# An earlier reload of h, a reordered slot table and rotary sums on VectorE in a residual tower

## The chip, the cores and the metric

The kernel runs on one core of one Trainium2 chip, in one launch. The time is the device time of that core in microseconds (us): the median of three runs, beside which their smallest and largest are given.

## What is computed

The input is 8 images of 256 tokens, 256 channels wide (2048 tokens in all). Five layers follow one another, the last four of them residual. Cut to what matters:

```
h = s4_kernel(x)                                   # 256 x 256 per image
h = h + gated_layer(layernorm(h))
h = h + experts_0(layernorm(h))                    # 8 experts, one per token
h = h + attention(layernorm(h))                    # 16 heads of 16, causal
h = h + experts_1(layernorm(h))                    # 8 experts with capacity, second choice, shared fallback

def experts_0(t):
    p = softmax(t @ switch_w + switch_b); e = argmax(p)
    return p[e] * (gelu(t @ w1[e] + b1[e]) @ w2[e] + b2[e])

def attention(x):
    q, k, v = x @ Wq.T, x @ Wk.T, x @ Wv.T         # split into heads
    q, k = rope(q), rope(k)                        # x * cos + x_rot * sin
    return softmax(mask(q @ k.T / 4)) @ v @ Wo.T

def experts_1(x):
    first, second = top_k(softmax(x @ rw.T + rb), 2)
    # a token goes to its first expert while that holds under 256 tokens, else to its
    # second while there is room, else through the shared pair sw1, sw2
    return gelu(x @ w1[e] + b1[e]) @ w2[e] + b2[e]
```

## The kernel before

The residual h lies in SBUF as 16 tiles of 128 tokens x 256 channels (`tower_h`; NT = 16). The program has one stage per layer. A stage is one or more blocks of code, in which each engine has its own instruction list; the engines meet through semaphores, and a block ends with a barrier of all engines. In the profiled execution the first experts (`moe0`) run from 417 to about 622 us, attention (`attn`) from there to 918, and the second experts (`moe1`) to the end.

**Experts** (`experts`, called twice). The router gives each token an expert; the tokens are sorted by expert into blocks of 128 rows, 23 blocks in moe0 and 24 in moe1. The block numbers and places follow from `dest`, the sorted position of each token: its low 7 bits (`part[:, 0]`) are the slot inside the block, the rest (`part[:, 1]`) is the block. VectorE makes `block_h` and `ids` (the token's number at its block), then `slot_h`, for each tile of tokens a 128 x 128 table of ones and zeros that says which slot each token takes: four operations over four tiles each (L1425), each followed by a signal. TensorE multiplies `slot_h` with `ids`, tile by tile, into `ids_ps` (L1586 and the next), and VectorE turns the result into row numbers: `lane_f` (L1435), `from_row` for the gathers and `to_row` for the scatters. Between the two, VectorE works out `owner`, the expert of each block (four small operations with waits between them). Then the blocks run: GpSimd gathers the rows of a block, TensorE multiplies with the weights of its expert, GpSimd scatters the result to `h_mid` in HBM (L1254). The scatters go by turns to two semaphores, `y_stored`.

SP only loads biases and late weights in this block and clears spent semaphores (L1229 to L1234), and then has nothing to do until the block's end.

**Attention** (`attention`). SP waits for the scatters and reloads h from `h_mid` in two transfers: two tiles, then fourteen (L1722). Thirteen transfers of weights for the second experts follow it on the same queue. ScalarE's queue loads the projections and, last, the rotary table (`attn_table`, L1913). GpSimd fills `v`, `qk` and the mask (L1734 ff.). VectorE makes the layer norm's statistics of the first two tiles (L1791), then of the others. TensorE waits for all three loads and for 13 signals of set-up work (`made`) and runs eight idle products (`idle_products`, L1992): a product of the mask with the identity whose result nobody reads.

Then 8 batches (images) of four steps each, four heads a step, in a pipeline over batches written out by hand: in the steps of batch b, eight pieces of batch b+1 are prepared (normalise, project, rotate, transpose; two pieces a step) and what is left of batch b-1 is finished. In a step TensorE computes scores into `attn_s_ps` (L2037) and adds the mask (L2041), VectorE takes their maximum over the keys (L1854, two operations), TensorE turns the maximum (L2049, into `attn_t_ps`), computes the shifted scores (L2060), ScalarE takes the exponential into a part of `tower_w_all` (L1940), GpSimd sets what lies in the future to zero (`hide_future`, L1763), and TensorE multiplies with v (`weigh`, L2070), turns the result back (L2079), turns the output (L2087) and projects it (L2095).

Rotation: VectorE multiplies the projected q and k of a tile (`attn_f_ps`, PSUM) with the two halves of the table into `t1` and `t2`, three operations (L1842, L1844). GpSimd adds `t1` and `t2` into `qk` in its `rope_sum`, for both tiles after the mask of step 1 (`roped` is its signal), and TensorE transposes `qk` (L2024). The last batch prepares no next one. The tail after it (`finish`) weighs, turns and projects the last step; the barrier and moe1's first transpositions follow.

## Time and profile before

| what | value |
|---|---|
| median of three runs | 1142.42 us (1140.16 to 1145.21) |
| the profiled execution: its own time | 1141.33 us |
| its span | 1139.5 us |
| TensorE busy (PE) | 955.2 us, 84% |
| VectorE busy (DVE) | 648.3 us, 57% |
| ScalarE busy (ACT) | 457.0 us, 40% |
| GpSimd busy (POOL) | 189.4 us, 17% |

All is taken from one execution, recorded by the hardware profiler. The span runs from the first to the last recorded instruction; the execution's own time is 1.8 us longer. A line number is that of the statement which issued an instruction. PEld is TensorE's loading of stationary operands, which overlaps its products. PEclk is the clock that TensorE was granted, as a share of full speed (2.4 GHz); it has one lower level, 1.2 GHz, so a stretch with 0.75 was half the time at each. "Idle before" is what an engine waited ahead of an instruction, and the name behind the arrow is what it waited for last.

### The profile page before, as it was taken

What the parts mean: (1) busy time and instruction counts of PE and PEld (TensorE: products, weight loads), DVE (VectorE), ACT (ScalarE), POOL (GpSimd) and SP (SyncE); (2) the same over time, 40 slices, a digit from 0 to 9 for tenths busy, and PEclk for the clock granted to TensorE, in tenths of its full rate; (3) what the DMA queues carried; (4) which work ended last, traced back from release to release, by engine and by line L of the source; (5) the groups of instructions that cost most, each with busy time, mean ns of one, the idle gap of its engine ahead of it and who ended that gap; (6) DMA issues with size and microseconds to landing.
All of it is one profiled execution on the core that took longest, in us unless ns stands there. A gap on an engine that the chain in (4) does not pass through costs nothing. (4 is left out here: it accounts for less than half of the span.)

```text
span 1139.5 us, 21145 instructions
## 1 busy us (share of the span) xinstructions
PE 955.2 (84%) x7856; PEld 701.3 (62%) x7856; DVE 648.3 (57%) x1256; ACT 457.0 (40%) x801; POOL 189.4 (17%) x270
## 2 busy tenths in 40 slices
PE   2069889959999985999995689989988657999997
PEld 2069757624444444999995345555555445999996
DVE  6999477689999955444431644444444255333331
ACT  1046345568888841333332133333333321333331
POOL 3600000000000001222223122221222101222221
PEclk9999989979999996999998899999999966999999
DMA  2000230001120192011111930000000071111110
GB/s 53 0 1 0 73 158 1 0 1 38 37 74 37 57 387 94 29 38 35 33 34 43 409 142 1 2 0 0 0 0 1 1 288 33 35 34 39 39 28 1
DMA packets 18657, 64.76 MB, mean 57 GB/s; under 512 B 5949, under 2 KB 10175, under 8 KB 13600
## 3 DMA queue, kind: packets, MB, share of 16 engines
q1 hardware_dynamic: 12720, 48.09, 11.0%
q0 software_dynamic: 4512, 10.46, 3.3%
q10 hardware_dynamic: 1360, 5.34, 1.2%
q8 instruction: 41, 0.67, 0.2%
q14 instruction: 24, 0.20, 0.1%
HBM read 55.39 MB, written 10.45 MB: 58 GB/s over the span
## 5 line engine op out<-in xcount | busy, mean ns | idle before, releaser
L1517 ACT ACTIVATE moe1c_hid<-moe1c_h_ps,moe1c_wa 128x128 f32<-128x128 f32 x192 | 54.9, 368 | 139.4 <-PE moe1c_h_ps L1608 139.4
L1517 ACT ACTIVATE moe0c_hid<-moe0c_h_ps,moe0c_wa 128x128 f32<-128x128 f32 x184 | 52.6, 368 | 124.4 <-PE moe0c_h_ps L1608 124.4
L1608 PEld LDWEIGHTS moe1c_h_ps<-moe1c_xt,moe1c_wa 128*128 128x128 f32 x768 | 91.7, 196 | 2.9 <-issue 1.8
L546 PE MATMUL s4b_prod<-s4b_vd,s4b_cw 128*64 128x64 f32 x1024 | 60.3, 225 | 39.4 <-DVE s4b_cw L510 39.4
L1608 PE MATMUL moe1c_h_ps<-moe1c_xt,moe1c_wa 128*128 128x128 f32 x768 | 92.1, 279 | 1.2 <-DVE moe1c_xt L1462 1.2
L1854 DVE TENSOR_REDUCE attn_qk<-attn_s_ps 128x4 f32<-128x512 f32 x64 | 58.4, 955 | 59.0 <-PE attn_s_ps L2041 59.0
L1608 PEld LDWEIGHTS moe0c_h_ps<-moe0c_xt,moe0c_wa 128*128 128x128 f32 x736 | 88.2, 197 | 2.9 <-issue 1.8
L1608 PE MATMUL moe0c_h_ps<-moe0c_xt,moe0c_wa 128*128 128x128 f32 x736 | 88.6, 280 | 1.2 <-DVE moe0c_xt L1462 1.2
L1622 PE MATMUL moe1c_y_ps<-tower_w_all,moe1c_hid 128*128 x384 | 86.7, 379 | 0.0
L546 PEld LDWEIGHTS s4b_prod<-s4b_vd,s4b_cw 128*64 128x64 f32 x1024 | 60.1, 141 | 39.8 <-issue 39.8
L1622 PE MATMUL moe0c_y_ps<-room,moe0c_hid 128*128 x368 | 83.1, 379 | 0.0
L1622 PEld LDWEIGHTS moe1c_y_ps<-tower_w_all,moe1c_hid 128*128 128x128 f32 x384 | 71.2, 190 | 8.7
L1763 POOL TENSOR_SCALAR_AFFINE_SELECT tower_w_all<-tower_w_all 128x512 f32<-128x512 f32 x64 | 39.9, 647 | 207.3 <-ACT tower_w_all L1940 207.3
L1622 PEld LDWEIGHTS moe0c_y_ps<-room,moe0c_hid 128*128 128x128 f32 x368 | 68.2, 190 | 8.4
L1940 ACT ACTIVATE tower_w_all<-attn_s_ps 128x1536 f32<-128x1536 f32 x32 | 46.4, 1451 | 47.3 <-PE attn_s_ps L2060 47.3
L1031 ACT ACTIVATE big<-big 128x2048 f32<-128x2048 f32 x32 | 60.2, 1909 | 12.7 <-DVE big L956 12.0
L1031 ACT ACTIVATE gatec_e_second<-gatec_e_second 128x2048 f32<-128x2048 f32 x32 | 60.1, 1908 | 12.2 <-DVE gatec_e_second L956 12.2
L1074 PE MATMUL gatec_s_ps<-big,gatec_diag 64*64 64x512 f32 x512 | 61.1, 618 | 4.3 <-ACT big L1031 4.3
L1074 PE MATMUL gatec_s_ps<-gatec_e_second,gatec_diag 64*64 64x512 f32 x512 | 58.6, 595 | 0.0
L1462 DVE COPY moe1c_xt<-moe1c_t_ps 128x256 f32<-128x256 f32 x24 | 10.2, 425 | 66.1 <-PE moe1c_t_ps L1597 66.1
L1251 POOL DMA_INDIRECT moe1c_x<-rows,moe_from_row x24 | 24.0, 999 | 140.9 <-DVE tower_y L1474 109.6
L1239 POOL MEMSET moe0a_ones<- 128x128 f32 x1 | 0.2, 205 | 282.8 <-POOLq L897 282.8
(454 smaller groups left out, 1752.9 us busy)
## 6 DMA issues: line engine op xcount, KB each, us to landing
tower_w_all<-f_w SPq DMA_DIRECT2D x9, 1028.0 KB, 17.4
tower_w_all<-f_w SPq DMA_DIRECT2D x9, 1024.0 KB, 22.6
big<-f_w SPq DMA_DIRECT2D x8, 1028.0 KB, 12.9
room<-f_w SPq DMA_DIRECT2D x8, 1024.0 KB, 4.7
rows<-tower_h ACTq DMA_DIRECT2D x2, 2080.0 KB, 9.7
big<-a_neg SPq DMA_DIRECT2D x1, 4096.0 KB, 17.9
tower_h<-h_mid SPq DMA_DIRECT2D x1, 1792.0 KB, 10.8
moe_b_all<-f_b SPq DMA_DIRECT2D x1, 1152.0 KB, 6.8
```

Source lines behind the costliest of these rows:

```text
L546: last = nc.tensor.matmul(prod[hf][rows, g, :], cw[:, hf, k, g, :], vd[:, hf, m, g].rearrange("p k a -> p (k a)"), start=k == 0, stop=k == 3)
L1031: nc.scalar.activation(part, part, ACT.Exp).then_inc(e_ready, 1)
L1074: last = mm(s_ps[par][to, r, cols], lhs[of], rhs[of, cols], start=start, stop=stop)
L1239: g.memset(ones[:], 1.0).then_inc(cleared, 1)
L1251: nc.gpsimd.indirect_dma_start(x[:, j % XB], None, rows, at).then_inc(x_loaded[j % XB], 16)
L1462: v.tensor_copy(xt[:, par].rearrange("p c n -> p (c n)"), t_ps[par][:, 0:DM]).then_inc(xt_ready, 1)
L1517: nc.scalar.activation(hid[:, par, m], h_ps[par][:, m], gelu, bias=wa[:, par, DC * FF + m:DC * FF + m + 1]).then_inc(hid_ready, 1)
L1608: last = mm(h_ps[par][:, m], wa[:, par, c * FF + m * P:c * FF + (m + 1) * P], xt[:, par, c], start=c == 0, stop=c == DC - 1)
L1622: last = mm(y_ps[par][:, 0:DM], hid[:, par, m], w2_all[:, bass.ds(e, 1), m].rearrange("p e d -> p (e d)"), start=m == 0, stop=m == FC - 1)
L1763: last = g.affine_select(out=own, in_=own, compare_op=ALU.is_ge, fill=0.0, base=0, pattern=[[0, 4], [1, P]], channel_multiplier=-1)
L1854: vv.tensor_reduce(qk[:, par, k, 0, a, :, DK], s_ps[:, :, cols], AX.X, ALU.max).then_inc(max_ready, 1)
L1940: nc.scalar.activation(pt[:, ub], s_ps[:, :, 0:SW], ACT.Exp, scale=DK ** -0.5).then_inc(exp_ready, 1)
```

## The change

Five parts:

- *Reload.* `experts` takes a `reload`. In moe0, SP waits inside the block for `rows_stored` and for all scatters, and issues the two transfers of h there; the semaphores for them are made outside. In attention SP waits for both, and for ScalarE's three loads, ahead of the transfers of weights.
- *Slot table* (both experts). 16 operations with one scalar per partition (the low bits as float32, `low_f`, a new small copy) take the place of the four over four tiles. TensorE's waits count in fours. The four operations for `owner` stand behind `to_row`. A wait of TensorE for `ids_ready` that another one covers is dropped.
- *Memset of qk*: from GpSimd to the front of VectorE's list.
- *Rotary sums*: GpSimd's `rope_sum` is gone; VectorE adds `t1` and `t2` of a tile right behind their three products.
- *Idle products in the last batch*: four ahead of each turning of the maximum, four more in the second step and two more in the third behind the shifted scores, and three ahead of each of the four parts of `finish`: 34 in all.

```
 experts, SP
                 for done_with in spent:
                     sp.sem_clear(done_with)
+                if reload is not None:
+                    sp.wait_ge(rows_stored, 16)
+                    for par in range(2):
+                        sp.wait_ge(y_stored[par], 16 * ((NBLK + 1 - par) // 2))
+                    for loads, ts in zip(*reload):
+                        sp.dma_start(h[:, ts], result.rearrange("(t p) d -> p t d", p=P)[:, ts]).then_inc(loads, 16)
 experts, VectorE
+                v.tensor_copy(low_f[:], part_i[:, 0]).then_inc(chain, one())
                 v.tensor_copy(part[:], part_i[:]).then_inc(parted, 1)
+                settled()
...
-                for c in range(4):
-                    ts = slice(4 * c, 4 * c + 4)
-                    v.tensor_tensor(slot_h[:, ts], spread(slot_no[:], 1, 4), spread(part[:, 0, ts], 2, P),
-                                    ALU.is_equal).then_inc(slots_ready, 1)
-                (the four operations for owner: moved behind to_row)
+                for t in range(NT):
+                    v.tensor_scalar(slot_h[:, t], slot_no[:], low_f[:, t:t + 1], None, op0=ALU.is_equal).then_inc(slots_ready, 1)
 experts, TensorE
-                        pe.wait_ge(slots_ready, t // 4 + 1)
+                        pe.wait_ge(slots_ready, t + 4)
...
-                pe.wait_ge(ids_ready, 1)
 attention, SP
-                for par in range(2):
-                    sp.wait_ge(y_stored[par], 16 * stored[par])
-                for loads, ts in zip(h_loaded, PARTS):
-                    sp.dma_start(h[:, ts], stored_rows.rearrange("(t p) d -> p t d", p=P)[:, ts]).then_inc(loads, 16)
+                for loads in h_loaded:
+                    sp.wait_ge(loads, 16)
+                sp.wait_ge(loaded, 48)
 attention, GpSimd
-                g.memset(qk[:], 0.0).then_inc(made, one())
                 g.memset(mask[:], 0.0).then_inc(made, one())
+                one()
...
-                def rope_sum(b, par, again):
-                    (for each tile k: wait for the products, add t1 and t2 into qk, signal roped)
 attention, VectorE
+                vv.memset(qk[:], 0.0).then_inc(made, 1)
                 block_stats(0)
...
-                def piece(b, par, u):
+                def piece(b, par, u, again=True):
                     if u in (1, 2):
                         k = u - 1
-                        dve.wait_ge(roped, upto(b - 1, TPB, k + 1))
...
+                        dve.wait_ge(by_dve, upto(b, 8, 3 * k + 3))
+                        if again:
+                            dve.wait_ge(max_turned, upto(4 * (b - 2) + 3))
+                        vv.tensor_tensor(qk[:, par, k].rearrange("p f a c d -> p (f a c) d")[:, :, 0:DK],
+                                         t1[:, k], t2[:, k], ALU.add).then_inc(roped, 1)
 attention, TensorE, step
                         if not last:
                             piece(b + 1, 1 - par, 2 * a)
+                        else:
+                            idle_products(f_ps[:], 4)
...
+                        if last and a == 1:
+                            idle_products(f_ps[:], 4)
+                        elif last and a == 2:
+                            idle_products(f_ps[:], 2)
```

How the change moves instructions shows at three places. The first is SP's list at the border from moe0 to attention; L1222 and L1717 are the ends and starts of blocks, and what an instruction waits for stands in brackets. Before:

```order
L1229 DMA moe_b_all<-f_b 128x2048
L1232 DMA room<-f_w 128x2048
L1234 ISA x68
L1222 UNCONDITIONAL_BRANCH
L1717 UNCONDITIONAL_BRANCH [waits barrier_Pool_Activation_PE_DVE_SP_release]
L1722 DMA tower_h<-h_mid 128x2x256 [waits y_stored1,y_stored0]
```

After:

```order
L1230 DMA moe_b_all<-f_b 128x2048
L1233 DMA room<-f_w 128x2048
L1235 ISA x68
L1241 DMA tower_h<-h_mid 128x2x256 [waits y_stored1,y_stored0,moe0s_rows_stored]
L1241 DMA tower_h<-h_mid 128x14x256
L1223 UNCONDITIONAL_BRANCH
L1721 UNCONDITIONAL_BRANCH [waits barrier_Pool_Activation_PE_DVE_SP_release]
L1727 DMA tower_w_all<-f_w 128x2056 [waits attn_loaded,h_loaded1,h_loaded0]
```

The reload has moved ahead of the barrier, and the first transfer of weights has new waits.

The second is VectorE in attention's loop, from the products of the first tile to the maximum of the scores. Before:

```order
L1840 ISA [waits attn_roped]
L1842 TENSOR_TENSOR attn_t<-attn_f_ps,attn_table 128x512 [waits attn_piece_done]
L1844 TENSOR_TENSOR attn_t<-attn_f_ps,attn_table 128x256 x2
L1852 REGISTER_ALU
L1854 TENSOR_REDUCE attn_qk<-attn_s_ps 128x4 [waits attn_scored]
```

After:

```order
L1831 TENSOR_TENSOR attn_t<-attn_f_ps,attn_table 128x512 [waits attn_piece_done]
L1833 TENSOR_TENSOR attn_t<-attn_f_ps,attn_table 128x256 x2
L1835 REGISTER_ALU
L1838 TENSOR_TENSOR attn_qk<-attn_t 128x32x16 [waits attn_max_turned,attn_by_dve]
L1846 REGISTER_ALU
L1848 TENSOR_REDUCE attn_qk<-attn_s_ps 128x4 [waits attn_scored]
```

A sum (512 elements per partition, L1838) stands between the products and the maximum, and the wait for GpSimd's last sum is gone.

The third is TensorE in the tail of attention. Before:

```order
L1992 MATMUL attn_o_ps<-attn_mask_h,tower_ident_h 128x512 x3
L2070 MATMUL attn_a_ps<-tower_w_all 32x256 x4
L2070 MATMUL attn_a_ps<-tower_w_all 32x128 x4
L2079 MATMUL attn_t_ps<-tower_ident,attn_oc 128x128 x2
L2087 MATMUL attn_o_ps<-tower_ident,tower_w_all 128x128 x4
L2095 MATMUL attn_o_ps<-attn_wo,tower_w_all 128x256 x4
```

After:

```order
L1986 MATMUL attn_o_ps<-attn_mask_h,tower_ident_h 128x512 x3
L1986 MATMUL attn_f_ps<-attn_mask_h,tower_ident_h 128x512 x3
L2064 MATMUL attn_a_ps<-tower_w_all 32x256 x4
L2064 MATMUL attn_a_ps<-tower_w_all 32x128 x4
L1986 MATMUL attn_f_ps<-attn_mask_h,tower_ident_h 128x512 x3
L2073 MATMUL attn_t_ps<-tower_ident,attn_oc 128x128 x2
L1986 MATMUL attn_f_ps<-attn_mask_h,tower_ident_h 128x512 x3
L2081 MATMUL attn_o_ps<-tower_ident,tower_w_all 128x128 x4
L1986 MATMUL attn_f_ps<-attn_mask_h,tower_ident_h 128x512 x3
L2089 MATMUL attn_o_ps<-attn_wo,tower_w_all 128x256 x4
```

Three idle products, into the bank of the pieces, stand ahead of each of the four parts of the tail.

## Rows read from the trace of the kernel before

**Rows 1.** Timeline at the border: start, us, engine, line, tile, count, [idle before].

```profile
616.91 0.98 POOL L1254 DMA_INDIRECT h_mid<-tower_y,moe_to_row  x1 [2.47 <-DVE tower_y L1474]
...
622.02 0.89 SPq L1722 DMA_DIRECT2D tower_h<-h_mid  x2
...
622.12 1.80 POOL L1734 MEMSET tower_w_all<- 128x2048 f32 x1 [4.23 <-POOLq L1222]
...
623.87 3.51 POOL L1735 MEMSET attn_qk<- 128x4096 f32 x1
...
624.83 0.75 DVE L1791 BATCH_NORM_STATS2 attn_six<-tower_h 128x6 f32<-128x256 f32 x2 [8.70 <-DMA tower_h<-h_mid]
...
631.47 3.48 PE L1992 MATMUL attn_s_ps<-attn_mask_h,tower_ident_h 128*128 128x512 bf16 x8 [16.42 <-DMA attn_table<-rope]
```

**Rows 2.** Transfers issued from 610 to 650: queue, count, size, us to landing.

```profile
tower_h<-h_mid SPq DMA_DIRECT2D x1, 1792.0 KB, 10.8
...
h_mid<-tower_y,moe_to_row POOLq DMA_INDIRECT x2, 2.1
...
attn_table<-rope ACTq DMA_DIRECT2D x1, 32.0 KB, 8.1
```

**Rows 3.** Stretches: us, busy of PE, PEld, DVE, ACT, POOL, PEclk, DMA.

```profile
845.00:877.00 32.00, 29.04 (x284) 17.36 (x284) 14.24 (x27) 11.35 (x17) 7.50 (x10) 1.00 0.00 0
877.00:910.00 33.00, 23.52 (x264) 13.70 (x264) 9.95 (x18) 9.68 (x15) 6.13 (x10) 0.95 0.00 1
910.00:918.00 8.00, 5.39 (x15) 3.50 (x16) 1.24 (x4) 0.80 (x2) 0.10 (x1) 0.57 0.00 0
918.00:930.00 12.00, 9.33 (x104) 7.46 (x104) 7.80 (x31) 6.88 (x15) 0.40 (x7) 0.86 0.88 324
```

**Rows 4.** Waits of TensorE, 640 to 918: us in total, times, longest.

```profile
PE attn_f_ps L2024 <- POOL attn_qk L1754: 3.6, 7, 0.6
```

**Rows 5.** Timeline of one batch in attention's steady part.

```profile
723.15 1.23 POOL L1763 TENSOR_SCALAR_AFFINE_SELECT tower_w_all<-tower_w_all 128x512 f32<-128x512 f32 x2 [6.03 <-ACT tower_w_all L1940]
...
724.03 0.75 DVE L1844 TENSOR_TENSOR attn_t<-attn_f_ps,attn_table 128x256 f32<-128x256 f32 x2
...
725.05 1.82 DVE L1854 TENSOR_REDUCE attn_qk<-attn_s_ps 128x4 f32<-128x512 f32 x2 [0.27 <-PE attn_s_ps L2041]
...
727.55 0.38 PE L2049 MATMUL attn_t_ps<-tower_ident,attn_qk 128*128 128x128 f32 x2
...
734.43 1.82 DVE L1854 TENSOR_REDUCE attn_qk<-attn_s_ps 128x4 f32<-128x512 f32 x2 [3.50 <-PE attn_s_ps L2041]
...
735.73 0.63 PE L2024 MATMUL attn_f_ps<-tower_ident,attn_qk 128*128 128x128 f32 x4 [0.55 <-POOL attn_qk L1754]
...
737.06 0.38 PE L2049 MATMUL attn_t_ps<-tower_ident,attn_qk 128*128 128x128 f32 x2
```

**Rows 6.** Groups of VectorE's instructions: busy, mean ns of one, idle before.

```profile
L984 DVE TENSOR_TENSOR room<-room 128x512 f32<-128x512 f32 x4 | 2.8, 692 | 0.1
...
L774 DVE TENSOR_SCALAR gatea_acc<-gatea_xpad,gate_early_taps 128x256 f32<-128x256 f32 x32 | 9.1, 349 | 24.3 <-ACT gatea_xpad L699 24.3
```

**Rows 7.** Timeline of TensorE in the last batch and the tail.

```profile
887.88 0.44 PE L2049 MATMUL attn_t_ps<-tower_ident,attn_qk 128*128 128x128 f32 x2 [1.13 <-DVE attn_qk L1854]
...
898.71 1.13 PE L2095 MATMUL attn_o_ps<-attn_wo,tower_w_all 128*128 128x256 f32 x4
...
906.31 0.82 PE L1992 MATMUL attn_o_ps<-attn_mask_h,tower_ident_h 128*128 128x512 bf16 x3 [0.36 <-DVE tower_h L1869]
...
908.91 0.86 PE L2070 MATMUL attn_a_ps<-tower_w_all 128*32 128x256 f32 x16 [1.78 <-POOL tower_w_all L1763]
...
913.12 3.78 PE L2095 MATMUL attn_o_ps<-attn_wo,tower_w_all 128*128 128x256 f32 x8 [0.68 <-ACT tower_w_all L1951]
```

**Rows 8.** Timeline of VectorE at the slot table of the first experts.

```profile
434.86 2.49 DVE L1425 TENSOR_TENSOR moe0a_slot_h<-tower_slot_no,moe0a_part 128x512 bf16<-128x512 bf16 x4
...
438.28 0.17 DVE L1435 COPY moe0a_lane_f<-moe0a_a_ps 128x23 f32<-128x23 f32 x1
```

More of the change, by code:

```diff
@@ L1130, in experts @@
 def experts(nc, h_all, ident, tables, stage, rw, rb, router_loaded, capacity, groups, w1, w2, b2, gelu,
[L1131 removed]
+            rows, result, y, y_stored, spent, w1_early=None, w2_early=None, reload=None):
     NBLK = NTOK // P + groups - 1
@@ L1656, in attention @@
         stats_made = sem("stats_made")
-        PARTS = (slice(0, TPB), slice(TPB, NT))
-        h_loaded = [sem(f"h_loaded{i}") for i in range(2)]
         wqkv = sb("wqkv", [P, DC, 3 * DM])
@@ L1769, in step @@
                         hide_future(b, a)
-                        if not last and a == 1:
-                            rope_sum(b + 1, 1 - par, not first)
-                def pieces(b, par):
-                    rope_sum(b, par, False)
-                batches(pool, pieces, step, lambda b: None)
+                batches(pool, lambda b, par: None, step, lambda b: None)
             @block.vector
@@ L1892, in step @@
                         if not last:
-                            piece(b + 1, 1 - par, 2 * a)
-                            piece(b + 1, 1 - par, 2 * a + 1)
+                            piece(b + 1, 1 - par, 2 * a, not first)
+                            piece(b + 1, 1 - par, 2 * a + 1, not first)
                 def finish(b):
```

39 lines of the change are left out of this document (19 added, 20 removed).

## The prediction

> **What bounds the kernel now.** The last line of the program is far from the change, so I read by stage. First the border between the first experts' block and attention, in the timeline [rows 1] and the list of transfers [rows 2]. The last scatter of the experts is issued at 616.91, and a scatter lands 2.1 us later, at about 619.0. Yet the reload of h is only issued at 622.02: GpSimd closes the block, and the 4.23 us ahead of its first memset are put down to its own queue at the block's end. Then TensorE does nothing until 631.47. It has waited 16.42 us, at the end for the rotary table, whose transfer needed 8.1 us for 32 KB; it is the last of three small loads of ScalarE's queue that run beside the 1792 KB of the reload (10.8 us). So this border ends with a transfer, not with VectorE: VectorE's first statistics stand at 624.83, long before.
>
> Second, attention's steady part. TensorE is busy for 29.04 of 32 us there at the full granted clock [rows 3], so what it waits for counts. One of its waits is for GpSimd's rotary sum: seven times, 3.6 us in all [rows 4]. In the batch of [rows 5], TensorE's transposition of the rotated q and k (L2024, at 735.73) waits 0.55 us for it.
>
> Third, the end of attention. With no next batch to prepare, TensorE's share falls to 23.52 of 33 us [rows 3], and the granted clock falls with it: 0.95 in 877 to 910, 0.57 in 910 to 918, 0.86 in 918 to 930. Each of these is a mixture of the two levels 2.4 and 1.2 GHz, so half clock rules for 2 x 0.05 x 33 = 3.3 us, 2 x 0.43 x 8 = 6.9 us and 2 x 0.14 x 12 = 3.4 us.
>
> **The change part by part.** The sum is made against the profiled execution, 1141.33 us (span 1139.5); the median of the three runs, 1142.42, is 1.1 us above it.
>
> *The reload.* SP now waits for the scatters inside the experts' block and issues at about 619.1 and not at 622.02: 2.9 us earlier. Behind that wait SP has only the end of the block. It gets there at about 620.0 (the two issues took 0.89 us), still ahead of the 621.8 or so at which GpSimd closes the block, so the barrier should not move [rows 1]. TensorE does not gain 2.9 us, because its own wait ends with the table and not with the reload. ScalarE's three loads are still issued after the barrier. They gain only in that part of the reload is out of their way: I estimate that, with the two streams sharing evenly, what the reload has left when they start is a bit less than what the three loads need, and only the tail of the table runs alone. I take 0.7 us, with bounds 0 (no relief) and 2.9 (the loads gain all that the reload does). SP's new waits for the reload and the loads hold back thirteen transfers of weights for the second experts, which start at about 918 [rows 3]; nobody else is behind them.
>
> *The memset of qk* (128x4096) leaves GpSimd, where it took 3.51 us, and stands first on VectorE. No row shows such a memset there. A plain pass of VectorE (L984: 512 elements in 0.692 us, of which I put some 0.15 down to its start, so some 1.06 ns an element) gives 4.4 us [rows 6]; half of that, 2.2 us, would be a pass at two elements a turn. I take the worse. VectorE starts at 622.1, so its statistics start at about 626.5 where they started at 624.83, and the scale would be ready 1.7 us later than before. The cover is the table, which lands at about 630.7, and then the eight idle products (3.48 us) that TensorE runs before it needs the normalised rows [rows 1]. Cost nothing; without that cover, up to 1.7 us.
>
> *Rotary sums.* Sixteen sums leave GpSimd and follow their products on VectorE. L984 is the nearest row, both inputs in SBUF, 512 elements: 0.692 us [rows 6]. What they free: TensorE's wait for them, 0.55 us in six batches; the seventh, the first batch's, I leave out, since it returns as a wait for the maximum. The next wait in line is for the row maximum, at 737.06: the maximum (734.43 + 1.82) is there at 736.25, so TensorE can come 0.55 earlier without meeting it [rows 5]. Gain 6 x 0.55 = 3.3 us. What they cost: the sum of tile 0 stands between the products (end 724.78) and the next maximum (start 725.05). It starts at about 724.9 and pushes the maximum to 725.5 and its end to 727.3. TensorE asks for it at 727.55, when its own products are through [rows 5]. So it fits with 0.2 us to spare and costs nothing; each tenth beyond that costs 7 x 0.1 us. The sum of tile 1 stands before an idle stretch of 3.5 us (idle ahead of the maximum at 734.43). Bounds of this part: a gain of 3.6 and a loss of 7 x 0.5 less the gain, that is 0.
>
> *Idle products in the last batch.* 34 products of the kind of L1992: four in each of the four steps, four and two more in the second and third, and four times three in the tail. Three took 0.82 us at full clock, eight took 3.48 at half: 0.21 to 0.27 against 0.43 us each [rows 1, 7]. Four make 0.85 us and stand where TensorE waits 1.13 us for the maximum, the four and two more at its waits for the exponential, three where it waits 1.78 for the mask [rows 7]: at full clock I take all but about 0.2 us to be covered. If they keep the clock at full level as the next batch's pieces do in the batches before (1.00 in 845 to 877), the half-clock stretches go. The third step's projection then takes 1.13 and not twice that, but four idle products stand ahead of it: 0.3 us. In 910 to 918 the last projection (3.78 us for eight, against 1.13 for four at full clock) shrinks by 1.7, the turning before it by 0.5: 2.2 us. In 918 to 930 the 3.4 us at half clock shrink by half, 1.7, as TensorE's transpositions are what the next block waits for there. Sum 4.2 us, bounds 6.8 (half of all 13.6 us) and a loss of 7 (34 x 0.21, none covered).
>
> *The masks of the experts.* Four operations over 512 elements (2.49 us) become sixteen over 128 with a scalar for each partition [rows 8]. The nearest row is L774: one such scalar, 256 f32 elements, 0.349 us [rows 6]. Its fixed part is over 0.2 us whatever the rate, less some 0.09 overlap between neighbours, so sixteen take 16 x 0.16 = 2.6 to 16 x 0.2 = 3.2 us, about what the four took or up to 0.7 more; a copy of the low bits adds 0.1. But the four operations for the owners no longer stand ahead of the slot numbers: they fill most of the time from the last mask (434.86 + 2.49 = 437.35) to 438.28, 0.9 us, of which TensorE's last products take about half anyway. Per block a gain between 0.5 and a loss of 0.6; I take 0.25, so 0.5 us for both. The owners are late by as much, but their first reader is done long before the gathered rows arrive.
>
> Sum: 0.7 + 3.3 + 4.2 + 0.5 = 8.7, so 1141.33 - 8.7 = **1132.6**; with the runs' median as the base it is 1133.7. I predict 1133.
>
> **The rivals.** *The clock falls all the same.* TensorE's work in the tail stays scattered: waits of 1.13 to 1.78 us, of which the idle products fill 0.6 to 0.85. If half clock comes at 910 as before, the groups of three at 0.43 each outgrow their gaps by some 1.3 us and the 4.2 are gone: 1141.33 - 4.5 + 1.3 = 1138. For it: the clock fell in stretches of moderate load, 23.52 of 33 us. Against it: 34 x 0.21 brings that to over 29, as in the batches before.
>
> *VectorE and GpSimd get in each other's way.* GpSimd's mask of the future runs from 723.15 to 724.38, the sum from about 724.9: no overlap, 0.5 us apart [rows 5]. If they do meet, the sum waits for up to one select of the two (0.62 us), the maximum comes 0.4 too late and 7 x 0.4 = 2.8 us of the 3.3 are lost: 1136. The page "SBUF — State Buffer" of the Trainium skill (Who interferes with whom) speaks for this case: it says that a VectorE instruction with two inputs in SBUF contends with a GpSimd instruction that reads SBUF, and the sum is one where the products, with one input in PSUM, were not. The rows of before cannot show it for this pair.
>
> *The idle products land on the path* (the side of slower). Place: the last batch and the tail. The gap of 1.13 us is the point: four products fit at 0.21 each (0.85) and not at 0.43 (1.72). If the clock is already low when the batch starts, or the waits move, nothing is covered, and 7 us come on top of the other parts' 4.5: 1141.33 - 4.5 + 7 = 1144.
>
> *That the change does not do what it says* I can nearly exclude: the order has the sums on VectorE and the reload ahead of the block's end.
>
> **How the numbers follow.** Forecast 0.58, clock falls 0.24 (1138), VectorE and GpSimd meet 0.10 (1136), products on the path 0.08 (1144). Within the forecast the open terms are the reload (0 to 2.9), the masks (a gain of 1 to a loss of 1.2) and the clock (up to 2.6 more): 1129 to 1136. The range for 8 in 10 takes in the second and third case as well, 1129 to 1139. Under 0.5%, which is 5.7 us and about what a measurement of this kernel can tell from no change, lie times from 1136.7 to 1148.1. Faster: 0.93 of the forecast, a quarter of the second case, most of the third: 0.66. Slower: 0.03. The same: 0.31.
>
> **What would show it.** Right: the reload is issued near 619 while GpSimd's first memset of attention stays near 622; TensorE starts attention 0.5 to 1.5 us earlier; no wait of L2024's successor for a sum; the step of a batch shorter by about 0.5 us; granted clock 1.00 from 877 on to the end of the first transpositions of the second experts. Wrong: a first memset much later than 622 (the reload holds the block), waits for the maximum that grow in steps with a next batch, a granted clock below 0.9 in the last 8 us of attention, or slot numbers that come later in both experts' blocks.

## The result, and the profile after

The changed kernel took 1128.85 us, the median of five runs (1124.83 to 1130.45), against 1142.42 before: a ratio of 0.9879, with a 95% interval of 0.9861 to 0.9897. That is 13.6 us faster. The forecast was 1133, with a range from 1129 to 1139: the direction is right, the size is short by 4 us, and the time lies just outside the range. Six more runs (the first experiment) gave 1127.88 and 0.9891.

The profiled execution of the changed kernel took 1124.83 us (span 1123.1), which is 4.0 us below its median; that of before lay 1.1 below. So the traces differ by 16.4 us and the medians by 13.6. The starts of instructions that both programs have tell where the 16.4 us are:

| mark (start of the instruction) | before, us | after, us | gain in the stretch that ends at the mark, us |
|---|---|---|---|
| `dest` of the first experts (nothing is changed ahead of it) | 432.73 | 431.28 | 1.45 |
| second group of 32 products of the first experts | 452.18 | 448.70 | 2.03 |
| last scatter of the first experts | 616.91 | 613.43 | 0 |
| TensorE's first idle product in attention | 631.47 | 626.50 | 1.49 |
| first scores of the last batch | 877.31 | 868.82 | 3.52 |
| first transposition of the second experts | 917.94 | 906.64 | 2.81 |
| first product with `moe1a_hot` | 931.81 | 918.84 | 1.67 |
| second group of 32 products of the second experts | 961.02 | 944.63 | 3.42 |
| end | 1139.5 | 1123.1 | 0 |

The first 1.45 us are chance, ahead of any changed instruction: at 79 us the changed kernel still lies 1.1 us behind, and it gains some 2.6 where, in the stretch from 150 to 175, the granted clock happened to be higher (before, then after):

```profile
150.00:175.00 25.00, 20.79 (x88) 14.71 (x86) 21.17 (x67) 13.31 (x20) 0.00 (x0) 0.80 0.10 41
```

```profile
150.00:175.00 25.00, 20.79 (x98) 14.98 (x97) 23.82 (x74) 14.68 (x21) 0.00 (x0) 0.93 0.14 60
```

Over the fourteen profiles of this study, `part_i` of the first experts, behind the same code in all of them, starts anywhere from 430.67 to 434.12. So the total of a single profile carries some 3 us of this chance. A stretch at an undisturbed clock repeats far better: from the second group of products to the last scatter of the first experts both kernels need 164.73 us.

**The border** [rows 1, 2]. Timeline and transfers of the changed kernel:

```profile
613.43 0.98 POOL L1261 DMA_INDIRECT h_mid<-tower_y,moe_to_row  x1 [2.47 <-DVE tower_y L1481]
615.60 0.89 SPq L1241 DMA_DIRECT2D tower_h<-h_mid  x2
618.57 1.80 POOL L1736 MEMSET tower_w_all<- 128x2048 f32 x1 [4.15 <-POOLq L1223]
...
620.06 3.47 DVE L1812 MEMSET attn_qk<- 128x4096 f32 x1 [7.40 <-issue]
...
626.13 0.16 DVE L1809 TENSOR_TENSOR attn_rstd<-attn_rstd,attn_sum_ 128x2 f32<-128x2 f32 x1
...
626.50 3.58 PE L1986 MATMUL attn_s_ps<-attn_mask_h,tower_ident_h 128*128 128x512 bf16 x8 [14.93 <-DMA attn_table<-rope]
...
626.65 0.74 DVE L1823 TENSOR_SCALAR attn_xn<-tower_h,attn_mean,attn_rstd 128x256 f32<-128x256 f32 x2 [0.36 <-DMA attn_table<-rope]
...
629.88 0.63 PE L2002 MATMUL attn_f_ps<-tower_ident,attn_xn 128*128 128x128 f32 x4
```

```profile
tower_h<-h_mid SPq DMA_DIRECT2D x1, 1792.0 KB, 8.5
attn_wqkv<-w_qkv ACTq DMA_DIRECT2D x1, 768.0 KB, 6.8
...
attn_table<-rope ACTq DMA_DIRECT2D x1, 32.0 KB, 6.6
```

The reload is issued 2.17 us behind the last scatter, where it was 5.11; GpSimd's first memset stands 5.14 us behind it, where it was 5.21, so the barrier has not moved. The table needs 6.6 us and not 8.1, and TensorE starts 13.07 us behind the last scatter and not 14.56. VectorE's `rstd` is through at 626.29, 0.2 us ahead of TensorE's start. The normalised rows (`attn_xn`) then wait for the table too and are through at 627.39, and TensorE asks for them at 629.88, behind its idle products: of the cover of the memset some 2.5 us are left.

**Attention's steady part** [rows 3 to 5]. One batch of the changed kernel:

```profile
717.60 1.22 POOL L1757 TENSOR_SCALAR_AFFINE_SELECT tower_w_all<-tower_w_all 128x512 f32<-128x512 f32 x2 [6.03 <-ACT tower_w_all L1934]
...
719.26 0.69 DVE L1838 TENSOR_TENSOR attn_qk<-attn_t 128x512 f32<-128x512 f32 x1
...
719.87 1.82 DVE L1848 TENSOR_REDUCE attn_qk<-attn_s_ps 128x4 f32<-128x512 f32 x2
...
722.00 0.38 PE L2043 MATMUL attn_t_ps<-tower_ident,attn_qk 128*128 128x128 f32 x2
...
728.88 1.82 DVE L1848 TENSOR_REDUCE attn_qk<-attn_s_ps 128x4 f32<-128x512 f32 x2 [2.77 <-PE attn_s_ps L2035]
...
729.56 0.66 PE L2018 MATMUL attn_f_ps<-tower_ident,attn_qk 128*128 128x128 f32 x4
```

The sum takes 0.69 us, ends as the maximum starts (the two overlap by 0.08 us), and the maximum is there at 721.69, 0.3 us before TensorE asks for it. The transposition of the rotated rows (729.56) waits for nothing. Six batches are 0.59 us shorter each: 3.52 us.

**The tail** [rows 3, 7]. Three stretches of the changed kernel, and TensorE's last products of attention:

```profile
868.50:901.50 33.00, 28.66 (x295) 15.46 (x296) 9.95 (x18) 9.90 (x15) 6.10 (x10) 1.00 0.01 1
901.00:906.00 5.00, 4.56 (x22) 2.62 (x20) 0.87 (x3) 0.69 (x2) 0.00 (x0) 1.00 0.02 3
906.00:918.00 12.00, 7.71 (x104) 5.87 (x104) 8.94 (x35) 7.75 (x15) 0.49 (x7) 0.94 0.87 298
```

```profile
903.59 1.99 PE L2089 MATMUL attn_o_ps<-attn_wo,tower_w_all 128*128 128x256 f32 x8
```

TensorE is busy for 28.66 of 33 us, the clock is 1.00 up to 906, and the eight last products take 1.99 us and not 3.78. The last batch and the tail are 2.81 us shorter and the transpositions behind them 1.67.

**The experts**, from the row numbers to the first products, in the second block, before and after:

```profile
946.79 4.44 PE L1628 MATMUL moe1a_l_ps<-moe1a_slot_h,tower_ones_h 128*128 128x512 bf16 x10
...
948.79 1.62 POOL L1251 DMA_INDIRECT moe1c_x<-rows,moe_from_row  x1 [30.39 <-DVE moe_from_row L1437]
949.06 1.23 DVE L1452 COPY moe1c_wa<-tower_w_all 128x2056 f32 x1 [0.80 <-DVE moe_to_row L1441]
...
952.75 0.69 PE L1597 MATMUL moe1c_t_ps<-tower_ident,moe1c_xn 128*128 128x128 f32 x2 [1.52 <-DVE moe1c_xn L1456]
...
954.05 6.15 PE L1608 MATMUL moe1c_h_ps<-moe1c_xt,moe1c_wa 128*128 128x128 f32 x32 [0.61 <-DVE moe1c_xt L1462]
```

```profile
934.90 0.18 DVE L1441 SCALAR_TENSOR_TENSOR moe_to_row<-moe1a_lane_f,moe1a_row_f 128x24 int32<-128x24 f32 x1
...
935.61 1.02 POOL L1258 DMA_INDIRECT moe1c_x<-rows,moe_from_row  x1 [28.53 <-DVE moe_from_row L1437]
...
936.94 1.50 POOL L1258 DMA_INDIRECT moe1c_x<-rows,moe_from_row  x1 [0.30 <-issue]
937.09 1.23 DVE L1459 COPY moe1c_wa<-tower_w_all 128x2056 f32 x1 [0.81 <-DVE moe_owner L1449]
...
938.95 0.44 PE L1604 MATMUL moe1c_t_ps<-tower_ident,moe1c_xn 128*128 128x128 f32 x2 [1.00 <-DVE moe1c_xn L1463]
...
939.99 3.81 PE L1615 MATMUL moe1c_h_ps<-moe1c_xt,moe1c_wa 128*128 128x128 f32 x32 [0.61 <-DVE moe1c_xt L1469]
```

Here is what the forecast did not have. VectorE's copy of the first expert's weights needs to know the owner. Before, it starts 0.27 us behind the first gather and runs beside it, and the gather's issue takes 1.62 us; it ends 0.12 us after the copy. After, the owners are worked out later, the copy starts later, the first gather takes 1.02 us, and the second gather is the one that meets the copy (1.50). TensorE then waits 1.00 us and not 1.52 behind its idle products, and its first 32 products run at full clock: 3.81 us and not 6.15. In the first block the gather goes from 1.81 to 1.23 us and the products from 6.39 to 5.23. The row numbers themselves (from `part_i` to the end of `to_row`) come only 0.14 and 0.21 us sooner in the two blocks.

That the copy holds up the gather shows beyond these two: in all fourteen profiles, every gather that was still being issued when a copy ended was itself through 0.12 to 0.14 us behind it (1.41 to 1.82 us), and all others took 0.94 to 1.23 (six of these ended within the first 0.2 us of a copy).

The granted clock of the second block (column PEclk), before and after, from the idle products, or the moment in them at which it rose, into the first products:

```profile
946.79:958.90 12.11, 9.98 (x39) 6.50 (x38) 4.95 (x12) 1.06 (x4) 4.49 (x4) 0.50 0.18 44
```

```profile
937.14:943.80 6.66, 5.05 (x40) 4.21 (x38) 3.58 (x5) 1.14 (x4) 3.77 (x3) 1.00 0.32 80
```

Before, the ten idle products and most of the first 32 products run at half clock. After, the clock rises during the idle products and stays up.

### The profile page after: what moved, and what is told of

Read it like the earlier page. It is cut to its first block and busy times, and to the rows that moved or that the text cites. A ratio compares the mean times of both kernels' runs of the same rounds, so it can differ in the third digit from the quotient of the medians.

```text
span 1123.1 us, 21212 instructions
## 1 busy us (share of the span) xinstructions
PE 950.2 (85%) x7888; PEld 695.6 (62%) x7890; DVE 659.7 (59%) x1299; ACT 456.5 (41%) x801; POOL 167.0 (15%) x253
## 5 line engine op out<-in xcount | busy, mean ns | idle before, releaser
L1615 PEld LDWEIGHTS moe1c_h_ps<-moe1c_xt,moe1c_wa 128*128 128x128 f32 x768 | 89.4, 192 | 2.8 <-issue 1.6
L1615 PE MATMUL moe1c_h_ps<-moe1c_xt,moe1c_wa 128*128 128x128 f32 x768 | 89.8, 275 | 1.2 <-DVE moe1c_xt L1469 1.2
L1469 DVE COPY moe0c_xt<-moe0c_t_ps 128x256 f32<-128x256 f32 x23 | 9.8, 425 | 61.0 <-PE moe0c_t_ps L1604 61.0
```

Source lines behind the costliest of these rows:

```text
L1469: v.tensor_copy(xt[:, par].rearrange("p c n -> p (c n)"), t_ps[par][:, 0:DM]).then_inc(xt_ready, 1)
L1615: last = mm(h_ps[par][:, m], wa[:, par, c * FF + m * P:c * FF + (m + 1) * P], xt[:, par, c], start=c == 0, stop=c == DC - 1)
```

## Experiments

The base is the changed kernel unless another is named. Times are medians; ratios go to the kernel before on the same chip. The runs were made on several chips, on which the kernel before took 1141.73 to 1142.42 us, so where medians and ratios differ, the ratios count; from start to "next" means from the first of an expert block's first 32 products to the second group of 32 (some 0.83 us more than these products take by themselves).

| run | us | ratio, 95% interval | first gather's issue, blocks 1 and 2 | start to next, blocks 1 and 2 |
|---|---|---|---|---|
| before | 1142.42 | 1 | 1.81, 1.62 | 7.22, 6.97 |
| changed kernel | 1128.85 | 0.9879 (0.9861 to 0.9897) | 1.23, 1.02 | 6.05, 4.64 |
| changed kernel again | 1127.88 | 0.9891 (0.9871 to 0.9912) | 1.23, 1.02 | 6.13, 4.64 |
| no idle products in the last batch | 1132.0 | 0.9930 (0.9907 to 0.9953) | 1.23, 1.02 | 4.64, 4.64 |
| owners first | 1132.5 | 0.9928 (0.9910 to 0.9945) | 1.82, 1.62 | 7.12, 6.24 |
| four slot operations | 1126.89 | 0.9879 (0.9862 to 0.9897) | 1.23, 1.02 | 6.18, 4.64 |
| slot table and owners as before | 1134.22 | 0.9926 (0.9907 to 0.9945) | 1.82, 1.63 | 7.15, 6.27 |
| sums on GpSimd | 1134.24 | 0.9935 (0.9917 to 0.9953) | 1.23, 1.02 | 7.57, 4.63 |
| reload late | 1131.05 | 0.9897 (0.9879 to 0.9915) | 1.23, 1.02 | 7.51, 4.64 |
| no wait for the loads | 1148.11 | 1.0054 (1.0037 to 1.0071) | 1.23, 1.02 | 7.48, 4.64 |
| before, owners alone moved | 1139.77 | 0.9965 (0.9951 to 0.9979) | 1.23, 1.02 | 6.20, 4.64 |
| owners first, 14 idle products | 1127.57 | 0.9870 (0.9853 to 0.9888) | 1.82, 1.63 | 4.64, 4.64 |
| four slot operations, warm start | 1127.52 | 0.9872 (0.9853 to 0.9890) | 1.23, 1.02 | 4.64, 4.64 |
| the same, 14 idle products | 1121.96 | 0.9842 (0.9819 to 0.9864) | 1.23, 1.02 | 4.64, 4.64 |

### The changed kernel again

> The changed kernel once more, unaltered. Theory 1 (part of the profiled gain is chance of the clock): the profiled execution of the changed kernel was 4.0 us below its own median, and 1.4 us of its gain lie before 417 us, where nothing was changed. The stages that don't depend on the clock come out the same: 0.59 us a batch in attention, first gather of the experts issued in 1.0 to 1.3 us, last scatter to first idle product of attention 13.1 us. The first 32 products of the experts (5.23 us in the first block, 3.81 in the second, against 6.39 and 6.15 before) differ from these by a microsecond or more in at least one block. Theory 2 (the clock in the experts comes back earlier because of the change): 5.2 and 3.8 us again, within 0.2. Time 1126 to 1131 by the first, 1125 by the second.

A second profile with the same code: 6.13 and 4.64 us from start to next, as in the first (6.05, 4.64). So the second theory holds for the products, while the time is the one that the first had named (1126 to 1131; the six runs lie between 1125.31 and 1132.47). Two profiles do not exclude chance, however, and the table shows it: in the first block the changed kernel, this run, no idle products, sums on GpSimd and no wait all execute the same code, and need 6.05, 6.13, 4.64, 7.57 and 7.48 us from start to next. In the second block they need 4.64, 4.64, 4.64, 4.63 and 4.64.

### No idle products in the last batch

```
 step:   - else: idle_products(f_ps[:], 4)
         - if last and a == 1: idle_products(f_ps[:], 4)
         - elif last and a == 2: idle_products(f_ps[:], 2)
 finish: - idle_products(f_ps[:], 3)      (four times)
```

> The changed kernel without the 34 idle products in attention's last batch and tail. Prediction's theory: the granted clock falls near the end of attention as before, the last eight projections take 3.8 us and not 2.0, the second experts' transpositions run partly at half clock; loss 4.2 us, so a ratio to the changed kernel of about 1.004, and about 1133 us. Rival (the gain of 4.5 us there is chance of the clock): the tail shows a clock near 1.00 without them as well, and the loss is under 1 us. A further question: the second experts' first 32 products, 3.81 us with the idle products; if the tail's clock carries over to them they take about 6 us here, if not they may come out at either value.

1132.0, so 4.1 us lost by the medians, and the tail is as before: granted clock 0.50 in its last 5 us and 3.78 us for the eight products.

```profile
904.00:909.00 5.00, 4.07 (x10) 2.52 (x8) 0.22 (x1) 0.59 (x1) 0.00 (x0) 0.50 0.00 0
909.00:921.00 12.00, 9.78 (x104) 7.77 (x104) 7.34 (x28) 6.66 (x14) 0.49 (x7) 0.78 0.77 294
```

The second experts' first products still take 4.64 us to the next, so the tail's clock does not carry over to them.

### Owners first, and the slot table in four operations

One run puts the owners back and keeps the sixteen operations, one keeps the owners' new place with four operations, one undoes both:

```
 owners first:     - (four operations for owner behind to_row)
                   + (the same, behind the sixteen operations of the slot table)
 four operations:  - 16 x v.tensor_scalar(slot_h[:, t], slot_no[:], low_f[:, t:t + 1], ...)
                   + 4 x v.tensor_tensor(slot_h[:, ts], spread(slot_no[:], 1, 4), spread(part[:, 0, ts], 2, P), ...)
                   - v.tensor_copy(low_f[:], part_i[:, 0])
```

> The changed kernel with the four operations for the owners back between the slot table and the row numbers; the sixteen operations of the slot table stay. Theory 1 (the first gather was slowed by the copy of the first expert's weights on VectorE, which the owners' operations now hold back): the copy starts about 1.2 us behind the row numbers and runs beside GpSimd's first gather, whose issue takes 1.6 to 1.8 us again in place of 1.0 to 1.3; the row numbers come about 0.7 us later; the first transposition of the experts some 1.0 to 1.3 us later in each block, 2 to 2.6 us in all, so 1131 us. Rival (the order of the owners matters only by VectorE's time): 0.5 to 0.7 us in each block and the gather's issue stays at 1.0 to 1.3.

> The changed kernel with the slot table in four operations again (and without the copy of the low bits); the owners stay behind the row numbers. Theory 1 (the sixteen operations cost as much as the four, the gain in the experts comes from the owners' new place): the row numbers come 0.1 to 0.3 us earlier than in the changed kernel, the first gather's issue stays at 1.0 to 1.3 us, time within 1 us of the changed kernel's. Rival (the sixteen operations are what brings the 2 to 3 us of each router): 2 us or more slower in each block, about 1133 us.

> The changed kernel with the slot table and the owners both as before (four operations, owners ahead of the row numbers). Theory 1 (0.15 us of VectorE's time and 0.55 us of an undisturbed first gather in each block; the rest of the 5.4 us that the two routers gained in the profile is chance of the clock): the first gather's issue takes 1.6 to 1.8 us; 1.4 us slower than the changed kernel in all, about 1130 us, with the products of the first block of experts anywhere between 3.8 and 6.4 us. Rival (all 5.4 us come from these parts): 1134 us, with 6.2 to 6.4 us for these products in both blocks.

Owners first costs 4.6 us by the medians, 1132.5 against 1127.88 on the same chip, twice what was expected. The row numbers come 0.5 us later in each block, the first gather's issue is back at 1.82 and 1.62, and the first products slow down in both blocks. The trace of the second block:

```profile
937.28 4.07 PE L1634 MATMUL moe1a_l_ps<-moe1a_slot_h,tower_ones_h 128*128 128x512 bf16 x10
...
939.27 1.62 POOL L1258 DMA_INDIRECT moe1c_x<-rows,moe_from_row  x1 [29.07 <-DVE moe_from_row L1444]
939.54 1.23 DVE L1459 COPY moe1c_wa<-tower_w_all 128x2056 f32 x1 [0.80 <-DVE moe_to_row L1448]
...
943.26 0.44 PE L1604 MATMUL moe1c_t_ps<-tower_ident,moe1c_xn 128*128 128x128 f32 x2 [1.91 <-DVE moe1c_xn L1463]
...
944.30 5.41 PE L1615 MATMUL moe1c_h_ps<-moe1c_xt,moe1c_wa 128*128 128x128 f32 x32 [0.61 <-DVE moe1c_xt L1469]
```

Its granted clock, from the end of the idle products to the first products, and in the first 3.3 us of these:

```profile
941.34:944.20 2.86, 0.44 (x3) 0.20 (x2) 0.84 (x2) 0.00 (x0) 2.25 (x3) 1.00 0.38 100
944.30:947.60 3.30, 3.30 (x15) 3.30 (x16) 1.55 (x2) 0.00 (x0) 0.36 (x1) 0.50 0.30 69
```

TensorE stands still for 1.91 us behind its idle products; the clock, which had risen, falls again, and the products need 5.41 us for what takes 3.81 at full clock. The four operations, on the other hand, cost nothing: 1126.89. From `part_i` to the end of `to_row` they need 5.61 and 5.67 us in the two blocks, the sixteen 5.88 and 5.94. So the sixteen operations lose 0.27 us a block, and the gain in the experts comes from the new place of the owners. Undoing both gives 1134.22, as the rival expected (1134) and not the first theory (1130). Its products took 6.32 and 5.44 us, of which only the first lies in the rival's 6.2 to 6.4. The match of the time is in part luck: the profile lies 10 us above that of the changed kernel, and only 4.6 of these are in the two expert blocks; 1.9 lie ahead of them, and 2.5 are a half-clock stretch at 881 to 888 in attention.

### Sums on GpSimd

```
 - (VectorE) vv.tensor_tensor(qk[...], t1[:, k], t2[:, k], ALU.add).then_inc(roped, 1)
 + (GpSimd)  rope_sum as before, behind the mask of step 1
```

> The changed kernel with the rotary sums back on GpSimd (the memset of qk stays on VectorE). Prediction's theory: TensorE waits for the sum again, 0.55 us in six batches, each batch 0.59 us longer, 3.5 us in all, so about 1132 us. Rival (the sums on VectorE cost somewhere else what they save, in the waits for the maximum): the loss is under 2 us.

TensorE waits for the sum again, as often and as long as in [rows 4], and each of six batches is 0.59 us longer; the rival falls.

```profile
PE attn_f_ps L2025 <- POOL attn_qk L1757: 3.6, 7, 0.6
```

The time is 1134.24, some 6 us above the changed kernel. The trace accounts for 3.6 of these in the loop; another 2.2 stand at attention's start in this profile (54.2 us from TensorE's first idle product to the second batch, 52.0 in the changed kernel), where the clock was at half from 653.6 to 657, and whether that belongs to the edit stays open.

### Reload late, and no wait for the loads

```
 reload late:  the two transfers of h back in attention, with the weights right behind them
 no wait:      - for loads in h_loaded: sp.wait_ge(loads, 16)
               - sp.wait_ge(loaded, 48)
```

> The changed kernel with the reload of h back at attention's start, behind the barrier, and the transfers of weights right behind it. Theory 1 (ScalarE's three loads share the transfer engines with the reload, and land earlier by as much of it as is out of the way): last scatter to TensorE's first idle product 14.6 us again in place of 13.1, 1.5 us lost, about 1130 us. Rival (the border gained because VectorE's and GpSimd's set-up work was shared out anew): the first idle product stays at 13.1 us behind the last scatter.

> The changed kernel, but SP does not wait for the reload and ScalarE's three loads ahead of the transfers of weights. Theory 1 (the wait is needed: without it the weights stand beside the three loads as the reload did before): the rotary table lands 1 us or more later, TensorE's first idple product stands 14 us or more behind the last scatter in place of 13.1, 1 us or more lost. Rival (the wait has no effect, since the weights come behind the reload on their queue and the three loads are then nearly through): 13.1 us again.

With the reload late, TensorE's first idle product stands 14.22 us behind the last scatter (630.53 less 616.31) and not 13.07; the table needs 7.7 us, the reload 10.9. The direction of the first theory holds, with 1.2 us for its 1.5. The second profile of the changed kernel has 13.50 here, so the size is sure to half a microsecond only; and the times (ratios 0.9897 against 0.9879 and 0.9891) do not separate the two kernels.

Without the wait the loss is not 1 us but 20: 1148.11. From the last scatter to TensorE's first idle product it takes 31.81 us (648.92 less 617.11), and the time from there to the second experts is as in the changed kernel (280.03 against 280.14).

```profile
attn_wqkv<-w_qkv ACTq DMA_DIRECT2D x1, 768.0 KB, 11.7
attn_wo<-w_o ACTq DMA_DIRECT2D x1, 256.0 KB, 16.5
...
attn_table<-rope ACTq DMA_DIRECT2D x1, 32.0 KB, 25.4
```

```profile
648.92 3.53 PE L1983 MATMUL attn_s_ps<-attn_mask_h,tower_ident_h 128*128 128x512 bf16 x8 [33.68 <-DMA attn_table<-rope]
```

A table of 32 KB lands 25.4 us after its issue, because 13 MB of weights stand beside it. Before the change the weights stood right behind the reload on its queue, which ran until after the table had landed (at 631.5, the reload at about 633), and so never met it. The moved reload ends early, and only the new wait keeps the weights away.

### The owners alone, and a shorter standstill

```
 before, owners alone moved:   the four operations for owner behind to_row, in the kernel before
 owners first, 14 idle:        - for _ in range(10):  + for _ in range(14):   (mm(l_ps, ones_h, slot_h))
```

> The kernel before with one edit: the four operations for the owners stand behind the row numbers. Theory 1 (their place sets when the copy of the first expert's weights starts, hence the first gather's issue and then the clock of the first products): first gather's issue 1.23 us in the first block of experts and 1.02 in the second (1.81 and 1.62 in the kernel before), row numbers 0.4 to 0.5 us earlier, and the second block's first 32 products reach the next ones after 4.6 us, not 7.0; 4 to 5 us in all, so about 1137.5 us. Rival (the clock there comes from the idle products or another part of the change): about 2.3 us from VectorE and the gather, 1139.7 us, with 6 to 7 us for these products in both blocks.

> The kernel with the owners back ahead of the row numbers and sixteen slot operations (1132.5 us), with 14 idle products in place of 10 between the slot table and the first transposition of the experts. Theory 1 (what the clock does at the first 32 products follows from how long TensorE stands still after the idle products): the gap ahead of the first transposition falls from 1.9 to under 1 us in the second block and from 2.6 to about 1.3 in the first; the first 32 products of the second block reach the next ones after 4.6 us in place of 6.2, while the first gather's issue stays at 1.6 to 1.8 us; 1.6 us or more gained. Rival (the clock is late because the gather is late, whatever TensorE does in between): 6.2 us again, no gain.

The first run moves the owners and nothing else. The gather and the products do what the first theory said (1.23 and 1.02; 6.20 and 4.64), and the two stretches from `part_i` to the second group of products are 2.3 and 3.8 us shorter in the profile. Yet the median is only 2.3 us below the kernel before, which the rival had named (4.0 by the ratio; the eleven runs lie between 1134.78 and 1140.78), since attention, which this edit does not touch, was 3.1 us longer in the profile and the transpositions behind it 1.5, at a lower clock (0.5 at 653 to 660, 895 to 899 and 912 to 926). Whether that is chance or follows from the shift stays open.

The second run leaves owners and gather in their slow form and only adds four idle products a block:

```profile
935.65 4.62 PE L1634 MATMUL moe1a_l_ps<-moe1a_slot_h,tower_ones_h 128*128 128x512 bf16 x14
937.64 1.63 POOL L1258 DMA_INDIRECT moe1c_x<-rows,moe_from_row  x1 [29.09 <-DVE moe_from_row L1444]
...
941.54 0.44 PE L1604 MATMUL moe1c_t_ps<-tower_ident,moe1c_xn 128*128 128x128 f32 x2 [1.27 <-DVE moe1c_xn L1463]
...
942.59 3.81 PE L1615 MATMUL moe1c_h_ps<-moe1c_xt,moe1c_wa 128*128 128x128 f32 x32 [0.61 <-DVE moe1c_xt L1469]
```

The standstill falls from 1.91 to 1.27 us (in the first block from 2.64 to 0.22), the products take 3.81 us in both blocks, and the time falls by 4.9 us to 1127.57 (0.9870 against 0.9928). So a late gather does not slow the first products by itself: what TensorE does ahead of them decides. Which part of that does is not shown, since four more idle products both lengthen its work and shorten its standstill.

The granted clock at the 28 starts of a block in the fourteen profiles took three courses. In fifteen it rose ahead of the first 32 products and stayed up, behind standstills of 0.06 to 1.27 us. In nine it rose and fell again by the first few of these products, behind standstills of 1.49 to 2.64 us; the second block of owners first and of both as before are among them. In four it had not risen when the products began: in the second block of the kernel before (standstill 1.52 us) and in the first with the sums on GpSimd, the reload late and no wait (0.6 to 0.7 us, 7.5 us to the next). So in the second block of the kernel before, the slow products do not follow from the standstill alone. With 14 idle products the clock stayed up in all four starts.

Whatever the course, the place of the owners tells with ten idle products: from `part_i` to the second group of products the nine profiles with the owners behind the row numbers need 15.5 to 18.9 us in the first block and 15.1 to 15.8 in the second, the three with the owners first 19.2 to 19.5 and 18.0 to 18.9.

### A faster version

```
 attention, TensorE:
 - pe.wait_ge(loaded, 48); pe.wait_ge(made, 13); idle_products(s_ps[:, 0], 8)
 + 24 x mm(s_ps[:, 0], ident_h[:], spread(ident_h[:], 1, 4), start=True, stop=True, ...)
 + pe.wait_ge(loaded, 48); pe.wait_ge(made, 13)
 experts: slot table in four operations; in the second version 14 idle products for 10
```

> A version meant to beat the changed kernel: slot table in four operations (1126.9 us), and at attention's start 24 idle products of the identity with itself, ahead of TensorE's waits for the loads, in place of 8 of the mask behind them. Theory 1 (the eight products, 3.5 us at half clock, stand on the path behind the rotary table, which they only follow because the mask and the loads are waited for first): the first real transposition comes 2.5 to 3 us earlier, at about 13.5 us behind the last scatter in place of 16.5, at full clock; 1124 us. Rival (the granted clock falls again in the wait for the loads and the first pieces run at half clock): the gain is under 1 us.

> The version before this one, with 14 idle products in place of 10 ahead of the first transposition of both blocks of experts. Theory 1 (a shorter gap keeps the clock up): the first block's first 32 products reach the next ones after 4.6 us, where they took 4.6 to 7.6 in the runs with the owners behind the row numbers; 1 to 2 us gained, about 1123 us. Rival (the idle products at half clock reach past the row's arrival and delay the transposition): no gain, or up to 1 us lost.

The warm start alone gives 1127.52 (1121.14 to 1128.99), no gain by the median over 1126.89. In its profile the first real transposition stands 14.4 us behind the last scatter (625.33 less 610.93), where it stood at 16.45 (629.88 less 613.43): 2 us earlier and not 2.5 to 3, as it now waits for VectorE's normalised rows:

```profile
617.32 6.76 PE L1988 MATMUL attn_s_ps<-tower_ident_h 128*128 128x512 bf16 x24 [8.26 <-issue]
625.33 0.63 PE L2004 MATMUL attn_f_ps<-tower_ident,attn_xn 128*128 128x128 f32 x4 [1.25 <-DVE attn_xn L1824]
```

With 14 idle products the median is 1121.96 (1121.36 to 1127.74), the lowest of all. Its ratio, 0.9842, is 0.0037 under that of the changed kernel, which is 4.2 us, where the medians differ by 6.9; its interval (0.9819 to 0.9864) still overlaps that of the changed kernel (from 0.9861) and lies clear of the second series (from 0.9871).

## Why the prediction fell short

- **Reload: 0.7 us, bounds 0 to 2.9.** Measured 1.49 between the traces, and 1.2 (give or take half a microsecond) when it alone is undone. The steps hold: 2.9 us earlier, barrier unmoved, end set by the table. Mis-sized was the share of the relief: the streams do not share evenly, as the loads do not run beside the reload any more but behind it (the first packet of ScalarE's queue moves at 622.75, when the reload is nearly through). What the prediction passed over is the wait for the loads: it said that nobody else is behind SP's transfers, which is true, but without that wait these transfers hold up the table by some 19 us.
- **Memset: nothing, behind the table.** Right: 3.47 us where 4.4 was taken, and the normalised rows are there 2.5 us before TensorE needs them.
- **Sums: 3.3 us.** Measured 3.52 in the loop, 0.59 us in six batches. The maximum meets no wait, as worked out.
- **Idle products: 4.2 us.** Measured 2.81 and 1.67, together 4.48 in the profile, and 4.1 by the medians when they are taken out.
- **Masks and owners: 0.25 us a block.** This step failed, and it makes up most of the miss: for its 0.5 us the traces show 2.03 and 3.42, and the medians 4.6 when the owners alone are put back. VectorE's own time came out close to the forecast: the row numbers are there 0.14 and 0.21 us sooner. The sixteen operations cost 0.27 us more than the four, inside the bounds, though by luck: that their fixed part is over 0.2 us "whatever the rate" does not follow from the row, since at the 1.06 ns an element taken for L984 it would be under 0.1. The owners were counted as VectorE's time alone: "their first reader is done long before the gathered rows arrive". Their first reader is the copy of the weights, and the runs show that its early start was the harm: it held up GpSimd's issue of the first gather by 0.6 us, and with the later row numbers that put TensorE's first transposition 0.8 us later in the second block. The other 2.6 us of that block are the clock: the transposition took 0.69 us and not 0.44, and the first products 2.3 us more. The step had no term for the clock at all. That it follows the place of the owners is shown in the second block, in every profile with ten idle products; in the first block chance has a share of up to 3 us. How TensorE's later first transposition keeps the clock down stays open.
- **Rivals.** The clock did not fall in the tail (1.00 up to 906). VectorE and GpSimd did not meet in the batch (the select ends at 718.82, the sum starts at 719.26; over the sixteen sums there is one overlap, of 0.02 us), so what a sum and a select cost each other was not measured. They did meet in the experts, where the forecast did not look. The page "SBUF — State Buffer" of the Trainium skill tells of this pair (SBUF: two separate sides): an f32 copy inside SBUF on VectorE keeps GpSimd from writing the descriptors of a DMA that it issues. The trace agrees: the gather that meets the copy ends 0.12 us behind it, in the first place before the change (copy to 950.29, gather to 950.41) and in the second after it (copy to 938.32, gather to 938.44).

## What to carry to other kernels

An operation that moves changes what its readers meet: ask of each reader not only whether it gets its data in time, but what it will run beside when it starts earlier or later. Where TensorE has idled, its first products are priced by what it did just ahead of them, and here four more idle products were worth as much as the shorter path (ratio 0.9870 with the owners first, 0.9879 and 0.9891 with the owners moved). An early large transfer needs a look at what the queue issues behind it, since that moves too.

## What the hardware showed that was not expected

- ScalarE's first load, issued at 618.83, 3.2 us behind a reload of 1792 KB, needed 6.8 us, and the two loads behind it as long within 0.2 us. With the reload issued 0.3 us ahead of it, it needed 5.1 (before) and 4.9 (reload late), and the table 8.1 and 7.7. So the loads came behind the reload and not beside it. Next to 13 MB of weights the smallest took 25.4 us.
- The granted clock at the first 32 products was full in the second block in all eleven runs with the owners behind the row numbers or with 14 idle products, and in none of the three others; in the first block it was full in four of the runs, two of them with ten idle products. Whole groups of 32 products went from 3.81 to as much as 6.74 us by it.
- The last eight products of attention took 1.99 or 2.00 us in all eleven profiles with the idle products and 3.78 in the three without. Yet the clock fell to half once in the last batch in four of the eleven (owners first, both as before, reload late, warm start: between 873 and 888), at a cost of 1.3 to 2.6 us; chance of that size stays in every total here.
